# Strassen products in a new order, with all operand sums off GpSimd and S1 of the weights made by an adding DMA

**Trace summary.** One profiled execution on the slowest core, in us unless ns is written; L12 is line 12 of the kernel. 1 busy time (PEld: TensorE's weight loads), 2 busy tenths in 40 slices (PEclk: granted clock), 3 DMA queues, 4 the chain that ended last, 5 costly groups with the idle time before them and its releaser, 6 DMA issues.

```text
span 2565.4 us, 26543 instructions
## 1 busy us (share of the span) xinstructions
PE 2354.7 (92%) x10393; PEld 1900.8 (74%) x10393; DVE 2095.7 (82%) x1633; ACT 1184.6 (46%) x1258; POOL 1012.0 (39%) x351
## 2 busy tenths in 40 slices
PE   4968999999999989999999998998799999988999
PEld 3756777777787768887878876777677777776777
DVE  6578988988878988788788888887788879876886
ACT  3544344355455454554545554345444453455432
POOL 0053344425433543354344543253154344531541
PEclk8789999999999999999999999999999999998999
DMA  3302222213322443323423541012013220110111
GB/s 141 131 17 91 67 75 97 93 52 108 118 69 104 166 154 99 99 82 115 125 92 89 173 161 69 1 66 66 0 66 131 99 99 1 66 66 1 66 66 66
DMA packets 134618, 220.92 MB, mean 86 GB/s; under 512 B 5608, under 2 KB 63072, under 8 KB 134496
## 3 DMA queue, kind: packets, MB, share of 16 engines
q1 hardware_dynamic: 133984, 219.17, 25.3%
q10 hardware_dynamic: 512, 0.06, 0.0%
HBM read 173.08 MB, written 46.14 MB: 85 GB/s over the span
## 4 chain that ended last, share of the span: by engine, by line
PE 53%; DVE 30%; issue 8%; ACT 6%; POOL 2%; DMA 1%; SPq 0%; ACTq 0%; POOLq 0%; DVEq 0%
PE ps L769 48%; DVE ring_lo L1209 9%; DVE pb_lo L1209 6%; DVE pb_raw L1233 5%; DVE reg_c L1271 3%; ACT ring_hi L897 3%; PE tp L637 2%; ACT pb_hi L914 2%; PE ps L655 1%; DVE reg_h L1271 1%; DVE smx L1348 1%; POOL reg_h L583 1%; DVE reg_c L1310 1%; PE ps L664 1%; POOL reg_h L589 1%
## 5 line engine op out<-in xcount | busy, mean ns | idle before, releaser
L769 PE MATMUL ps<-pb_hi,ring_hi 128*128 128x512 f32 x3136 | 997.9, 400 | 160.6 <-DVE reg_h L1271 36.1
L769 PE MATMUL ps<-pb_lo,ring_hi 128*128 128x512 f32 x3136 | 981.7, 395 | 0.0
L769 PE MATMUL ps<-pb_hi,ring_lo 128*128 128x512 f32 x3136 | 979.0, 394 | 0.0
L769 PEld LDWEIGHTS ps<-pb_hi,ring_hi 128*128 128x128 f32 x3136 | 580.9, 191 | 330.2 <-issue 197.4
L769 PEld LDWEIGHTS ps<-pb_hi,ring_lo 128*128 128x128 f32 x3136 | 597.8, 191 | 128.6
L769 PEld LDWEIGHTS ps<-pb_lo,ring_hi 128*128 128x128 f32 x3136 | 597.0, 190 | 128.4
L914 ACT ACTIVATE pb_hi<-pb_raw 128x1024 fp32r<-128x1024 f32 x168 | 178.2, 1061 | 466.8 <-DVE pb_raw L1233 466.8
L1209 DVE TENSOR_TENSOR pb_lo<-pb_raw,pb_hi 128x1024 fp32r<-128x1024 f32 x168 | 240.2, 1430 | 148.7 <-ACT pb_hi L914 148.7
L1209 DVE TENSOR_TENSOR ring_lo<-reg_w,ring_hi 128x1024 fp32r<-128x1024 f32 x160 | 280.4, 1753 | 89.1 <-ACT ring_hi L897 89.0
L607 POOL TENSOR_TENSOR vs<-reg_w 128x1024 f32<-128x1024 f32 x32 | 90.6, 2830 | 476.8 <-DVE ring_lo L1209 476.8
L897 ACT ACTIVATE ring_hi<-reg_w 128x1024 fp32r<-128x1024 f32 x160 | 168.8, 1055 | 225.4 <-PE ps L769 219.3
(11 more groups left out here) (181 smaller groups left out, 2508.0 us busy)
## 6 DMA issues: line engine op xcount, KB each, us to landing
reg_w<-in_L_conv_W SPq DMA_DIRECT2D x64, 1024.0 KB, 5.7
reg_w<-wt_scratch SPq DMA_DIRECT2D x24, 1024.0 KB, 5.2
wt_scratch<-wnat SPq DMA_DIRECT2D x32, 512.0 KB, 6.6
reg_f<-x_scratch SPq DMA_DIRECT2D x24, 512.0 KB, 6.8
x_scratch<-reg_c SPq DMA_DIRECT2D x16, 512.0 KB, 5.8
reg_c<-x_scratch SPq DMA_DIRECT2D x16, 512.0 KB, 8.3
reg_c<-in_x SPq DMA_DIRECT2D x8, 512.0 KB, 7.2
reg_w<-in_x SPq DMA_DIRECT2D x8, 512.0 KB, 8.4
```

The source lines that it names most:

```text
L769: last = nc.tensor.matmul(ps[h][:, e * HALF:(e + 1) * HALF], w[:, e * P:(e + 1) * P], m, start=p in (P1, P5, P2) and k == 0 and i == 0, st ...
```

**Old kernel.**

| | before |
|---|---|
| time, median of 3 runs | 2565.09 us (2564.9 to 2568.96) |
| profiled execution: its time, its span | 2567.48 us, 2565.4 us |
| TensorE (PE) busy, matmuls | 2354.7 us, 92% |
| VectorE (DVE) busy | 2095.7 us, 82% |
| ScalarE (ACT) busy | 1184.6 us, 46% |
| GpSimd (POOL) busy | 1012.0 us, 39% |
| mean granted TensorE clock | 0.97 |
| chain that ended last, by engine | PE 53%, DVE 30%, issue 8%, ACT 6%, POOL 2% |

**Computes.**

```python
# layer 0, per batch: a decayed scan over the tokens, then a feed-forward
M = jnp.where(tmask[None, :, :, None], jnp.exp(log_M), 0.0)
ssm_out = jnp.einsum('btjr,bjrc->btrc', M, xn) + x
fn = _ln(ssm_out, g_ffn, b_ffn).reshape(b, s, d * d)          # d * d = 1024
h = jax.nn.gelu(fn @ W1 + bb1, approximate=False)             # W1: 1024 x 4096
y = (h @ W2 + bb2).reshape(b, s, d, d)                        # W2: 4096 x 1024
x = ssm_out + y
# layer 1, per batch: group norm, then attention over the channels
std = group_norm(x, gamma, beta)
values, keys, queries = (conv1x1(std, W, b) for W, b in ((Wv, bv), (Wk, bk), (Wq, bq)))   # W: 1024 x 1024
attention = softmax(jnp.matmul(queries, keys) * float(c) ** (-0.5), axis=2)
out = x + conv1x1(jnp.matmul(jnp.transpose(attention, (0, 2, 1)), values), Wd, bd)
```

**Modification.** The products run in the order P2, P1, P6, P7, P4, P5, P3. The A ring has 3 slots and the B pieces 4. GpSimd makes no sums: VectorE makes S2, S3, S4 of every unit and S1 where A isn't a weight; where A is a weight (14 units), a DMA that GpSimd issues reads quadrant A22 from DRAM and adds it onto A21 in SBUF. The B sums are all VectorE's: two at a time in place (`t1`, `t4`) where B may be overwritten, otherwise rebuilt from the quadrants (F1, UK). The weights of layer 1 come transposed, and the small vectors as columns, from the host, so that their transposes on chip go. The softmax's last scaling moves from VectorE to ScalarE, and batch 1's gain too; batch 1's decay rows are spread by 2 matmuls instead of 4. The hooks and the loads stand at other steps.

```diff
-P1, P6, P7, P4, P5, P3, P2 = range(7)
+
+
+P2, P1, P6, P7, P4, P5, P3 = range(7)
...
-LAST_P = {Q0: P4, Q1: P5, Q3: P3, Q2: P2}
+B_AT = {P2: B21, P1: B11, P4: B21, P5: B11, P3: B22}
+
+LAST_P = {Q0: P4, Q1: P5, Q3: P3, Q2: P1}
+FIRST = (P2, P6, P7, P4)
...
-SCAN_AT, SCAN_STEP = 4, 7
-NORM_AT = 60
-TOK_AT, TOK_STEP = 63, 3
-WT_STEPS = (1, 4, 8, 11)
+SCAN_AT, SCAN_STEP = 10, 7
+NORM_AT = 67
+TOK_AT, TOK_STEP = 71, 3
+
+SOFT_AT = (12, 13, 18, 19, 20, 20, 21, 22)
+A_SLOTS, B_SLOTS = 3, 4
...
-    wt_d = [a[f"L1_conv_W{n}"].rearrange("(i p) c -> i p c", p=P) for n in "kqvd"]
+    wt_d = {n: a[f"L1_conv_W{n}_T"].rearrange("(t p) c -> p t c", p=P) for n in "kqvd"}
...
+def weights(n):
+
+    return KINDS[n] in (F1, UK, UV, UD)
...
+def in_place(n):
+
+    return KINDS[n] not in (F1, UK)
+
+
+def differences(n):
+
+    return (P6, P7) if in_place(n) else (P6, P7, P4, P5)
...
-        ring_hi = sb("ring_hi", [P, 2, 4, 2 * P], F32R)
-        ring_lo = sb("ring_lo", [P, 2, 4, 2 * P], F32R)
-        pb_hi = sb("pb_hi", [P, 3, 2, HALF], F32R)
+        ring_hi = sb("ring_hi", [P, A_SLOTS, 4, 2 * P], F32R)
+        ring_lo = sb("ring_lo", [P, A_SLOTS, 4, 2 * P], F32R)
+        pb_hi = sb("pb_hi", [P, B_SLOTS, 2, HALF], F32R)
         with ExitStack() as g:
-            pb_raw = sb("pb_raw", [P, 3, 2, HALF], F32, g)
-        pb_lo = sb("pb_lo", [P, 3, 2, HALF], F32R)
-        us = sb("us", [P, 4, HALF])
...
-            def transposed_weights(gs):
...
-            def first_u(n, kh):
...
-            def s1(n, h):
...
-            def s2(n, h):
...
-            def s3(n, h):
...
-            def s4(n, h):
...
             for n in range(NU):
-                if KINDS[n] in (UO, UD):
-                    s1(n, 0)
-                    s1(n, 1)
-                    first_u(n, 0)
-                    first_u(n, 1)
-                    second_u(n, 0)
-                    second_u(n, 1)
-                else:
-                    first_u(n, 0)
-                    first_u(n, 1)
-                    second_u(n, 0)
-                    second_u(n, 1)
-                    s1(n, 0)
-                    s1(n, 1)
-                s2(n, 0)
-                s2(n, 1)
-                s3(n, 0)
-                s3(n, 1)
-                s4(n, 0)
-                s4(n, 1)
+                if weights(n):
+                    k = KINDS[n]
+                    src = w1_d[n % UNITS_F // 2] if k == F1 else wt_d[{UK: "k", UV: "v", UD: "d"}[k]]
+                    ready_a(pool, n, A21)
+                    pool.dma_start(quad(RW, A21), quad_in(src, A22), accum_op=ALU.add).then_inc(s1_in, 16)
...
-            def weight_hooks(gs):
...
-                if gs >= 2:
-                    act.wait_ge(mm_done, gs - 1)
+                if gs >= A_SLOTS:
+                    act.wait_ge(mm_done, gs - A_SLOTS + 1)
...
+                        if gs == step(B * UNITS_F + UNITS_A * b + 2, at + 3):
+                            act.wait_ge(rec_seq, T * b + i + 1)
+                            nc.scalar.activation(x, x, ACT.Copy, scale=smx[:, 3, t:t + 1]).then_inc(att_rdy, 1)
...
+            def s1(n, h):
+                if weights(n):
+                    return
+                ready_a(dve, n, A21)
+                ready_a(dve, n, A22)
+                x = a_half(n, A21, h)
+                nc.vector.tensor_tensor(x, x, a_half(n, A22, h), ALU.add).then_inc(a_sum, 1)
+
+            def s2(n, h):
+
+                ready_s1(dve, n, h)
+                dve.wait_ge(a_lo, step(n, 2 * P1 + h) + 1)
+                x = a_half(n, A11, h)
+                nc.vector.tensor_tensor(x, a_half(n, A21, h), x, ALU.subtract).then_inc(a_sum, 1)
+
+            def s3(n, h):
+                ready_a(dve, n, A22)
+                dve.wait_ge(a_sum, sum_count(n, f"S2_{h}"))
+                if h:
+                    dve.wait_ge(a_lo, step(n, 2 * P7) + 1)
+                elif n:
+                    dve.wait_ge(a_lo, step(n - 1, 2 * P7 + 1) + 1)
+                nc.vector.tensor_tensor(vs[:], a_half(n, A22, h), a_half(n, A11, h), ALU.subtract).then_inc(a_sum, 1)
+
+            def s4(n, h):
+
+                dve.wait_ge(a_sum, sum_count(n, f"S3_{h}"))
+                dve.wait_ge(a_lo, step(n, 2 * P6 + h) + 1)
+                ready_a(dve, n, A12)
+                x = a_half(n, A11, h)
+                nc.vector.tensor_tensor(x, a_half(n, A12, h), x, ALU.subtract).then_inc(a_sum, 1)
+
+            def sums(gs):
+                n, s = divmod(gs, STEPS)
+                if s == 0:
+                    s1(n, 0)
+                    t1(n, 0)
+                if s == 1:
+                    s1(n, 1)
+                    s2(n, 0)
+                    t1(n, 1)
+                if s == 2:
+                    s2(n, 1)
+                if s == 3:
+                    s3(n, 0)
+                if s == 4:
+                    s3(n, 1)
+                if s == 6:
+                    s4(n, 0)
+                if s == 7:
+                    s4(n, 1)
+
+            def t1(n, kh):
+
+                if not in_place(n):
+                    return
+                ready_b(dve, n, B12, kh)
+                dve.wait_ge(b_lo, piece(n, P1, kh) + 1)
+                x = b_half(n, B11, kh)
+                nc.vector.tensor_tensor(x, b_half(n, B12, kh), x, ALU.subtract).then_inc(t_sum, 1)
+
+            parts = [0]
+
+            def part(ins):
+
+                parts[0] += 1
+                ins.then_inc(b_part, 1)
+                dve.wait_ge(b_part, parts[0])
 
             def b_add(n, p, kh):
 
                 r = piece(n, p, kh)
+                x = pb_raw[:, r % B_SLOTS]
+                b11, b12, b21, b22 = (b_half(n, q, kh) for q in (B11, B12, B21, B22))
+                tt = nc.vector.tensor_tensor
                 slot_free(dve, r)
                 if p == P7:
+                    tt(x, b22, b12, ALU.subtract).then_inc(b_sum, 1)
+                elif p == P6 and in_place(n):
                     ready_b(dve, n, B22, kh)
-                    x, y = b_half(n, B22, kh), b_half(n, B12, kh)
-                elif p == P4:
-                    ready_b(dve, n, B21, kh)
-                    x, y = b_half(n, B21, kh), us[:, 2 * kh:2 * kh + 2, :]
+                    dve.wait_ge(t_sum, t_count(n, f"T1_{kh}"))
+                    tt(x, b22, b11, ALU.subtract).then_inc(b_sum, 1)
+                elif p == P6:
+                    for q in (B11, B12, B22):
+                        ready_b(dve, n, q, kh)
+                    part(tt(x, b22, b12, ALU.subtract))
+                    tt(x, x, b11, ALU.add).then_inc(b_sum, 1)
+                elif p == P5:
+                    tt(x, b12, b11, ALU.subtract).then_inc(b_sum, 1)
                 else:
-                    x, y = b_half(n, B12, kh), b_half(n, B11, kh)
-                nc.vector.tensor_tensor(pb_raw[:, r % 3], x, y, ALU.subtract).then_inc(b_sum, 1)
+                    part(tt(x, b21, b22, ALU.subtract))
+                    part(tt(x, x, b12, ALU.add))
+                    tt(x, x, b11, ALU.subtract).then_inc(b_sum, 1)
+
+            def t4(n, kh):
+
+                dve.wait_ge(b_sum, b_count(n, P6, kh))
+                dve.wait_ge(b_lo, piece(n, P2, kh) + 1)
+                x = b_half(n, B21, kh)
+                nc.vector.tensor_tensor(x, x, pb_raw[:, piece(n, P6, kh) % B_SLOTS], ALU.subtract).then_inc(t_sum, 1)
 
...
-            b_low(0, P1, 0)
-            b_low(0, P1, 1)
+            b_low(0, P2, 0)
+            b_low(0, P2, 1)
+            a_low(1)
             for gs in range(STEPS * NU):
                 q, h = divmod(gs, 2)
-                nxt = divmod(q + 1, PRODUCTS)
+                n, p = divmod(q + 1, PRODUCTS)
                 more = q + 1 < PRODUCTS * NU
-                if gs + 1 < STEPS * NU:
-                    a_low(gs + 1)
-                if h and gs:
+                if gs:
                     evict(gs - 1)
-                if more and nxt[1] in (P7, P4, P5):
-                    b_add(*nxt, h)
-                if not h and gs:
-                    evict(gs - 1)
+                if more and p in differences(n):
+                    b_add(n, p, h)
+                if gs + 2 < STEPS * NU:
+                    a_low(gs + 2)
                 if more:
-                    b_low(*nxt, h)
+                    if p == P6 and in_place(n):
+                        t4(n, h)
+                    b_low(n, p, h)
+                sums(gs)
                 beside(gs)
             evict(STEPS * NU - 1)
...
+        if name in _TRANSPOSED:
+            name, v = name + "_T", np.ascontiguousarray(v.T)
```

More of the change, by code:

```diff
@@ L92, in step, with b_count, t_count @@
     return STEPS * n + s
[L96 to L101, removed]
+SUMS = [("S1_0", 0), ("S1_1", 1), ("S2_0", 1), ("S2_1", 2), ("S3_0", 3), ("S3_1", 4), ("S4_0", 6), ("S4_1", 7)]
+def weights(n):
+    return KINDS[n] in (F1, UK, UV, UD)
 def sum_count(n, name):
-    return 12 * n + sums(n).index(name) + 1
+    return (len(SUMS) * n - 2 * sum(weights(m) for m in range(n)) + [s[0] for s in SUMS].index(name) + 1
```

(63 more changed lines are left out.)

320 lines of the change are left out of this document (129 added, 191 removed).

**After the run.** Change in run time: -5.3%.

| | before | after |
|---|---|---|
| time, median of 4 runs each | 2565.93 us | 2428.99 us (2428.14 to 2430.57) |
| ratio | | 0.9465, 95% interval 0.9449 to 0.9482 |
| span of the profiled execution | 2565.4 us | 2426.4 us |
| PE, DVE, ACT, POOL busy | 2354.7, 2095.7, 1184.6, 1012.0 us | 2283.6, 1979.9, 1171.8, 24.6 us |

What follows compares the result with a forecast made beforehand. The prediction took TensorE's matmuls as the floor: 145 start + 2136 + 20 hooks + 60 VectorE bursts + 30 unit borders and first products + 25 lower clock + 14 after the last product = 2430 us, range 2370 to 2510.

Steps and rivals of the forecast that it cites:

- start of the loop: Ahead of the product loop: the loop starts at 145 us, entered in the sum as 145.
- floor: Product loop on TensorE: 9408 matmuls at 0.227 us each, where nothing holds them, take 2136 us.
- after the last product: End of the kernel: 14 us for what follows the last product.
- GpSimd's sums stretch VectorE's work: VectorE beside GpSimd's long tensor_tensors: the same low part takes 1.23 us alone, 3.41 us beside two of 6.73 us.
- VectorE's bursts: First six steps of units like F2: about 33 operations, 40 us, against 33 us of products; 4 us stall a unit, 60 in all.
- hooks that stay: Hooks that remain after the change: 20 us in the sum.
- unit borders and first products: Borders between units and their first products: 30 us in the sum.
- lower clock: Stretches of TensorE at a lower clock: 25 us in the sum.
- The transposes: TensorE's weight transposes: the change drops 32 groups of 1.03 us, 33 us.
- The way to the other side: 14 adding DMAs of 1 MB, over 40 us each: VectorE stalls 15 us a unit, adding 210 us, 2640 us; slower 0.05.

**Why the prediction was right.**

The prediction was 2430 us, made as a sum: start of the loop at 145 us, a floor of 9408 matmuls at 0.227 us (2136 us), and 149 us for everything else, 14 us of it after the last product. The measured time was 2428.99 us. In the profile after, the loop starts at 141.5 us, its last matmul ends at 2422.0 us, and 4.4 us follow: 141.5 + 2136 + 144.5 + 4.4 = 2426.4 us, the span. That the sum came within the range is earned: it was built from the floor up, and the floor is nearly nine tenths of it. That it came within 1 us is luck, since its terms were off both ways (shown below) and the errors cancelled.

**The cause of the measured gain.** The gain of 137 us has three parts. Setting the softmax's maximum, exponential, reciprocal and scaling one step apart, with the scaling moved from VectorE to ScalarE, took 45 us off alone (2520.3 us). Host-laid weights took 16 us off alone (2550.0 us). Both together gave 2502.9 us, so they add up. The last 74 us come from the sums on VectorE in the new order *with* the deeper slots and the rounding two steps ahead: the kernel after with its old depth took 2502.2 us, no better than the first two parts without any move of the sums. So the move of the sums (S1 by the adding DMA included), the new order of the products and the small changes that came with them bought nothing in total by themselves. Unit by unit they did change the time: unit 0 fell from 104.9 to 87.3 us, and with GpSimd's sums cut to almost nothing it takes 85.3 us in the old order, so there it was GpSimd's sums. The second layer gained 15 us. But units 1 to 15 (the feed-forward but for the first unit) lost 38 us: an undisturbed F1 unit (first product of a pair) went from 76.8 to 83.6 us with VectorE busy 4 us longer, an F2 unit (the second) from 81.9 to 83.8 us with VectorE busy 7 us less, so the amount of its work alone doesn't explain the loss. The deeper slots and the longer lead then gave 44 us back in units 1 to 15 and 30 us in the second layer. Which of the two rings counts, and whether deeper slots would have paid without moving the sums, no run says. That the memory for them comes from the tiles which the move and the host-laid weights free is read from the code.

**The clock's share.** The mean granted clock was 0.97 before and 0.98 after, and it reads lower where TensorE pauses. By the two means and spans, matmuls at the lower clock explain at most some 28 of the 139 us between the spans (an estimate: 3% of 2565 us less 2% of 2426 us). It comes with the waits and goes with them: with the softmax set apart alone, the clock in its units went from 0.96 and 0.95 to 1.00.

**GpSimd's sums stretch VectorE's work.** The prediction took this from a low part at 1.23 us alone and 3.41 us beside GpSimd. It holds: after, every kind of low part has a mean of 1.22 us. With GpSimd's sums cut to 8 columns the kernel before took 2406.2 us, so they cost it 159 us, by sharing, by lateness and by the clock together. With 12 GpSimd operations that nobody waits for in each of the last 20 units, the kernel after took 2768.4 us, 17 us more for each of them. Of these 339 us the lower clock behind the new waits (0.942 in the mean instead of 0.980) is at most about 110 us, an estimate from the two means and spans. The change replaces a cost of 159 us by 312 operations more on VectorE (480 sums instead of 168). The Trainium skill, "SBUF — State Buffer", section "SBUF: two separate sides", calls the SBUF ports that VectorE and GpSimd share an exclusive lock, held for the whole instruction, and says that a VectorE operation with two SBUF inputs takes part in it against a GpSimd operation that reads SBUF. The trace agrees on which operations are slowed: beside GpSimd such operations took 2.24 to 3.39 us, an eviction with one input in PSUM 1.21 us, and over the whole kernel before the means are 2.38 and 1.21 us. Whether the loser waits or runs slower, no run here separates.

**VectorE's bursts.** The prediction priced 33 operations in the first six steps of a unit like F2, half of the excess hidden, 4 us of stall a unit, 60 us in all. The burst is there. This is VectorE in the kernel after in the third and fourth step of an F2 unit, by the timeline:

```profile
1252.52 1.22 DVE L1292 TENSOR_TENSOR reg_c<-ps,reg_c 128x1024 f32<-128x1024 f32 x1
1253.65 1.21 DVE L1236 TENSOR_TENSOR pb_raw<-reg_w 128x1024 f32<-128x1024 f32 x1
1254.78 1.22 DVE L1143 TENSOR_TENSOR ring_lo<-reg_h,ring_hi 128x1024 fp32r<-128x1024 f32 x1
1255.92 1.22 DVE L1254 TENSOR_TENSOR reg_w<-reg_w,pb_raw 128x1024 f32<-128x1024 f32 x1
1257.24 1.23 DVE L1143 TENSOR_TENSOR pb_lo<-pb_raw,pb_hi 128x1024 fp32r<-128x1024 f32 x1
1258.38 1.22 DVE L1168 TENSOR_TENSOR reg_h<-reg_h 128x1024 f32<-128x1024 f32 x1
1259.52 1.22 DVE L1292 TENSOR_TENSOR reg_c<-ps,reg_c 128x1024 f32<-128x1024 f32 x1
```

Six operations from one eviction to the next take 7.0 us, and TensorE's steps 2 to 5 there take 6.3, 6.7, 7.1 and 7.5 us against 5.4. The stall of an undisturbed F2 unit is 82.6 − 76.3 = 6.3 us, not 4: the slots hid less than was assumed. Against that, operations that follow each other start 1.13 to 1.14 us apart and not 1.22 us, and the other units whose A is no weight, UQ, US and UO, stall only 1.5 to 1.9 us. Over the fourteen units that makes 60 us again, by two errors that cancel.

**The other terms of the sum.** "Undisturbed" are units in which no scan, norm or statistics join (the last three F1 units, 79.5 us in the mean, and F2 at 82.6 us); what the others take beyond them is put down to these hooks.

| term | predicted, us | measured in the trace after, us |
|---|---|---|
| start of the loop | 145 | 141.5 |
| bursts in the 14 units whose A is no weight | 60 | 60 (8 × 6.3 and 6 × 1.5 to 1.9) |
| hooks that stay | 20 | about 51 (units 0 to 9 and the first UK) |
| unit borders and first products 30, lower clock 25 | 55 | 33 (26 in the F1 units, 7 in UK, UV and UD) |
| after the last product | 14 | 4.4 |

The hooks were priced at less than half of what they took. F1 units stand 2 to 11 us over their 76.3 us, 53 us in the eight of them (26 without the hooks), and the prediction had no line of their own for them. In units 10, 12 and 14 nearly all of it is one step, the first of P4 (the fifth of the unit's seven products), with 9.3, 7.7 and 9.1 us: for its B operand VectorE makes three dependent sums per half, as here in unit 12:

```profile
1199.15 1.21 DVE L1245 TENSOR_TENSOR pb_raw<-reg_f 128x1024 f32<-128x1024 f32 x1
1200.40 1.22 DVE L1246 TENSOR_TENSOR pb_raw<-pb_raw,reg_f 128x1024 f32<-128x1024 f32 x1
1201.65 1.23 DVE L1247 TENSOR_TENSOR pb_raw<-pb_raw,reg_f 128x1024 f32<-128x1024 f32 x1
1202.80 1.22 DVE L1143 TENSOR_TENSOR ring_lo<-reg_w,ring_hi 128x1024 fp32r<-128x1024 f32 x1
1204.01 1.23 DVE L1143 TENSOR_TENSOR pb_lo<-pb_raw,pb_hi 128x1024 fp32r<-128x1024 f32 x1
```

With the old sums and slots, and only the softmax and the weights changed, no step of such an F1 unit took more than 6.0 us and the unit 76.8 us, against 78.4 to 80.1 us in the kernel after. The lower clock is no term beside these, since it slows the same stretches: from 160 us on, stretches of 120 us and more read 0.98 to 1.00, and the whole loop's shortfall adds up to about 20 us at most (an estimate from these readings and 0.83 around the start). The 14 us after the last product could have been read from the kernel before, where 4.4 us follow it.

**The transposes.** The prediction called 33 us of transposes removed but, counting from the floor, had no need of them in the sum. Alone they gave 16 us: in units where VectorE sets the pace, TensorE's transposes fill time that it would wait.

**The way to the other side.** The prediction feared the 14 adding DMAs: over 40 us each, 2640 us. They land in 8.5 to 17.1 us, VectorE's first sum on the quadrant starts 29 us or more after the issue, no wait of VectorE ends with one of them, and GpSimd is held 1.28 us for each. With S1 on VectorE instead the kernel took 2446.1 us, so the DMA saves 17 us. The Trainium skill, "DMA: Bandwidth & Descriptors", section "SWDGE vs HWDGE vs iDMA", ties an accumulate during a DMA to GpSimd as the issuing engine; this kernel issues it so, and no run here tries another.

**What it missed.** Nearly half of the gain, 63 of the 139 us between the spans, lies in the units US and UV, which carry the softmax. The diff showed the hand-overs moved, and the prediction had no term for them. That it lost nothing by this it owes to counting from the floor up, where a chain that is gone costs nothing; it did not know that there was one to go. A forecast that subtracts gains from the old time, with 33 us of transposes and the sharing, would have had to find it.

**What to carry to other kernels.**

Where a kernel is near its floor in its quiet stretches, forecast from the floor up, with the trace's own price of one operation, and count the operations of the burst, not of the average; price the hooks from the units that carry them, and the end from the old trace. Moving work from an engine that slows another onto that other engine can come out even: here it paid nothing in total with the old slots, and 73 us more came with one slot more in each ring and one more step of lead. A value that goes VectorE, ScalarE, VectorE within one step of an in-order pipeline stops both queues behind it: a step of distance between the links, with the last of them moved to the less busy engine, gave 45 us.

**What the runs showed of the hardware.**

With 240 GpSimd tensor_tensors of 128x1024 in float32 added to the kernel after, which nobody waits for (2978 ns each in the mean, 715 us in all), VectorE was busy 425 us longer (2404.9 against 1979.9 us) and the kernel took 339 us more. The stretches where TensorE paused for VectorE also read a lower granted clock, 0.93 and 0.95 in an F1 and an F2 unit of that run against 1.00 without the added operations:

```profile
1221.60:1321.50 99.90, 82.17 (x337) 65.79 (x336) 88.29 (x54) 41.47 (x46) 36.34 (x12) 0.93 0.12 42
1321.50:1417.60 96.10, 82.42 (x338) 65.11 (x338) 86.44 (x58) 31.00 (x32) 36.43 (x13) 0.95 0.20 55
```

An adding DMA of 1 MB from DRAM onto SBUF took 8.5 to 17.1 us to land, 9.8 us in the median; the plain loads of the same size of the feed-forward weights took 5.6 us in the median.
